# Local attention: reciprocal norm of the queries as the exponential's scale, tokens split in an own stage

### Which function is being tuned?

```python
h = shift_token(x)
q, k, v = jnp.split(h @ wqkv, 3, axis=-1)         # 8 heads of 64
q = l2norm(q) * qs
k = l2norm(k) * ksc
q, k = rotary_xpos(q, k)                          # linear in q and in k, token by token
sim = jnp.einsum('bhwid,bhwjd->bhwij', q * 8.0, k)   # QK_SCALE = 8, windows of 64, look back one
sim = jnp.where(mask, -jnp.finfo(sim.dtype).max, sim)
attn = jax.nn.softmax(sim, axis=-1)
x = x + (attn @ v) @ wo
```

### What does the change do?

The queries are no longer multiplied by their reciprocal norm. The keys still are, now as a product of half the size, and the factor 8 goes into the rotary table of the queries. The subtraction is gone: a small VectorE instruction forms minus the maximum times the reciprocal norm (nbias), and ScalarE reads the scores from PSUM, head by head (eight activations of 128x128), with the reciprocal norm as scale and nbias as bias. The transposes into banks 0 and 1 now wait for all of the previous sequence's exponentials. On ScalarE the first four exponentials stand before the raw copy and the square, the other four behind them. VectorE's addition of the sines is split in two instructions, keys first, then queries straight into rot. The transposing and splitting of the tokens gets a stage of its own (L_HT), one step ahead of the projection.

```diff
-L_OFFSET = 3
-L_AFTER_F = 4
+L_OFFSET = 2
+L_AFTER_F = 3
...
-    L_PROJ, L_ROT, L_SCORE, L_WEIGH, L_OUT = range(5)
+    L_HT, L_PROJ, L_ROT, L_SCORE, L_WEIGH, L_OUT = range(6)
...
-        F_AT.append(at + NS - 1)
+        F_AT.append(at + NS)
...
+        nbias = sb("nbias", [128, 2, HL])
...
+        def ht_bank(g):
+            return LB_QK if g == 0 else LB_HT
...
                     eng.wait_ge(l_rot.sem, after(l_rot, g))
-                    eng.wait_ge(l_sub.sem, after(l_sub, g - 1))
+                    eng.wait_ge(l_exp.sem, after(l_exp, g - 1))
...
-                    s = t - L_PROJ
+                    s = t - L_HT
...
                 def exps(c):
                     s = t - L_SCORE
                     g, b = layer * NS + s, s % 2
-                    eng.wait_ge(l_sub.sem, after(l_sub, g, c + 1))
-                    p = prob[:, b, c * CH:(c + 1) * CH, :].rearrange("p a b -> p (a b)")
-                    eng.activation(p, p, ACT.Exp, scale=SCALE_L).then_inc(l_exp.sem, 1)
+                    eng.wait_ge(l_nb.sem, after(l_nb, g))
+                    eng.wait_ge(l_pt.sem, after(l_pt, g - 2, c + 1))
+                    for i in range(CH):
+                        h = c * CH + i
+                        eng.activation(prob[:, b, h, :], ps[:, LB_S + c, i * 128:(i + 1) * 128], ACT.Exp,
+                                       bias=nbias[:, b, h:h + 1], scale=rn[:, b, 2 * i + c:2 * i + c + 1])\
+                           .then_inc(l_exp.sem, 1)
...
                 if active(L_SCORE):
                     qk_T()
-                if active(L_PROJ):
+                if active(L_HT):
                     tokens_T()
                 if active(L_WEIGH):
                     prob_T(0)
                     prob_T(1)
                 if active(L_OUT):
                     o_T()
+                if active(L_HT):
+                    high_part()
+                if active(L_SCORE):
+                    exps(0)
                 if active(L_PROJ):
-                    high_part()
                     raw_qk()
                     square_qk()
                 if active(L_SCORE):
-                    exps(0)
                     exps(1)
                 if active(L_ROT):
                     value()
...
-                    both = t1[:, b, :, :].rearrange("p a b -> p (a b)")
-                    eng.tensor_tensor(both, both, t2[:, b, :, :].rearrange("p a b -> p (a b)"), ALU.add)\
-                       .then_inc(l_add.sem, 1)
+                    eng.tensor_tensor(t1[:, b, 1, :], t1[:, b, 1, :], t2[:, b, 1, :], ALU.add).then_inc(l_add.sem, 1)
+                    eng.wait_ge(l_qkt.sem, after(l_qkt, g - 2))
+                    eng.tensor_tensor(rot[:, b, 0:INNER], t1[:, b, 0, :], t2[:, b, 0, :], ALU.add).then_inc(l_rot.sem, 1)
...
-                    eng.tensor_tensor(rot[:, b, :].rearrange("p (h d) -> p h d", d=DL),
-                                      t1[:, b, :, :].rearrange("p a (h d) -> p (a h) d", d=DL),
-                                      bc(rn[:, b, :].unsqueeze(2), [128, 2 * HL, DL]), ALU.mult)\
+                    eng.tensor_tensor(rot[:, b, INNER:2 * INNER].rearrange("p (h d) -> p h d", d=DL),
+                                      t1[:, b, 1, :].rearrange("p (h d) -> p h d", d=DL),
+                                      bc(rn[:, b, HL:2 * HL].unsqueeze(2), [128, HL, DL]), ALU.mult)\
...
-                def subtract(c):
+                def exp_bias():
                     s = t - L_SCORE
                     g, b = layer * NS + s, s % 2
-                    eng.wait_ge(l_max.sem, after(l_max, g, c + 1))
-                    eng.wait_ge(l_pt.sem, after(l_pt, g - 2, c + 1))
-                    eng.tensor_tensor(prob[:, b, c * CH:(c + 1) * CH, :],
-                                      ps[:, LB_S + c, :].rearrange("p (h k) -> p h k", k=128),
-                                      bc(top[:, b, c * CH:(c + 1) * CH].unsqueeze(2), [128, CH, 128]),
-                                      ALU.subtract).then_inc(l_sub.sem, 1)
+                    eng.wait_ge(l_max.sem, after(l_max, g))
+                    eng.wait_ge(l_rn.sem, after(l_rn, g))
+                    eng.wait_ge(l_exp.sem, after(l_exp, g - 2))
+                    eng.scalar_tensor_tensor(nbias[:, b, :].rearrange("p (c i) -> p c i", c=2),
+                                             top[:, b, 0:HL].rearrange("p (c i) -> p c i", c=2), -1.0,
+                                             rn[:, b, 0:HL].rearrange("p (i c) -> p c i", c=2), ALU.mult, ALU.mult)\
+                       .then_inc(l_nb.sem, 1)
...
                     squares()
+                    clamp()
                     cosines()
-                    clamp()
-                if active(L_PROJ):
+                if active(L_HT):
                     split_tokens()
                 if active(L_ROT):
                     add_sines()
                 if active(L_SCORE):
                     maxima(0)
                     maxima(1)
-                    subtract(0)
-                    subtract(1)
+                    exp_bias()
                 if active(L_ROT):
                     unit_norm()
...
-    ropel = np.stack([cos * scale, sin * scale, cos / scale, sin / scale], axis=1)
+    ropel = np.stack([8 * cos * scale, 8 * sin * scale, cos / scale, sin / scale], axis=1)
```

More of the change, by code:

```diff
@@ L48, in build @@
     SCALE_X = float(DX) ** -0.5
-    SCALE_L = 8.0
     ROWS = 32
@@ L204, in build @@
         l_raw, l_sq, l_v, l_ss, l_ssc, l_rn = (signal(n) for n in ("l_raw", "l_sq", "l_v", "l_ss", "l_ssc", "l_rn"))
-        l_t2, l_t1, l_rot = signal("l_t2", 2), signal("l_t1"), signal("l_rot")
-        l_add = signal("l_add")
+        l_t2, l_t1 = signal("l_t2", 2), signal("l_t1")
+        l_add, l_rot, l_nb = signal("l_add"), signal("l_rot", 2), signal("l_nb")
         l_qkt, l_qktc = signal("l_qkt"), signal("l_qktc")
-        l_s, l_max, l_sub, l_exp, l_pt, l_ptc, l_pv, l_rsum, l_o = (
-            signal(n, HL // CH) for n in ("l_s", "l_max", "l_sub", "l_exp", "l_pt", "l_ptc", "l_pv", "l_rsum", "l_o"))
+        l_s, l_max, l_pt, l_ptc, l_pv, l_rsum, l_o = (
+            signal(n, HL // CH) for n in ("l_s", "l_max", "l_pt", "l_ptc", "l_pv", "l_rsum", "l_o"))
+        l_exp = signal("l_exp", HL)
         l_ot, l_otc, l_wo = signal("l_ot"), signal("l_otc"), signal("l_wo")
@@ L415, in project_v @@
                         eng.wait_ge(x_topc.sem, after(x_topc, s))
+                    if s == NS - 1:
+                        eng.wait_ge(l_htc.sem, after(l_htc, s - NS + 2))
                     eng.matmul(ps[:, BIN, 256:384], hT[:, s % HTB, 1, :], wx[:, 2, :], start=True, stop=True)\
@@ L478, in tokens_T @@
                     if layer == 0 and s == 0:
+                        eng.wait_ge(x_q.sem, after(x_q, NS - 1))
+                    if layer == 0 and s == 1:
                         eng.wait_ge(x_topc.sem, after(x_topc, NS - 1))
                         eng.wait_ge(x_v.sem, after(x_v, NS - 2))
-                    if layer == 0 and s == 1:
+                    if layer == 0 and s == 2:
                         eng.wait_ge(x_v.sem, after(x_v, NS - 1))
-                    eng.transpose(ps[:, LB_HT, 0:128], y_all[:, s, :], ident[:, :]).then_inc(l_ht.sem, 1)
+                    eng.transpose(ps[:, ht_bank(g), 0:128], y_all[:, s, :], ident[:, :]).then_inc(l_ht.sem, 1)
                 def project(dst, b, c):
@@ L554, in prob_T @@
                     g = layer * NS + s
-                    eng.wait_ge(l_exp.sem, after(l_exp, g, c + 1))
+                    eng.wait_ge(l_exp.sem, after(l_exp, g, (c + 1) * CH))
                     eng.wait_ge(l_o.sem, after(l_o, g - 1, c + 1))
@@ L649, in expand @@
                         eng.wait_ge(wf_in, (layer + 1) * (16 * N_WF_IN))
-                        eng.wait_ge(l_sub.sem, after(l_sub, g + NS - 1))
+                        eng.wait_ge(l_exp.sem, after(l_exp, g + NS - 1))
                     if s == 1:
@@ L771, in tokens_T @@
                     H = D // 2
-                    eng.activation(hTl[0:H, b, :], ps[0:H, LB_HT, 0:128], ACT.Copy).then_inc(l_htc.sem, 1)
-                    eng.activation(hTl[H:D, b, 1:128], ps[H:D, LB_HT, 0:127], ACT.Copy).then_inc(l_htc.sem, 1)
+                    eng.activation(hTl[0:H, b, :], ps[0:H, ht_bank(g), 0:128], ACT.Copy).then_inc(l_htc.sem, 1)
+                    eng.activation(hTl[H:D, b, 1:128], ps[H:D, ht_bank(g), 0:127], ACT.Copy).then_inc(l_htc.sem, 1)
                 def prob_T(c):
@@ L903, in _ @@
             begin(eng, x_stat, x_mv, x_ve, x_norm, x_q, x_max, x_rsum, x_o, x_res,
-                  x_stat2, x_mv2, x_ve2, y_in, l_hh, l_hr, l_ss, l_ssc, l_t1, l_add, l_rot, l_max, l_sub, l_rsum, l_o, y_attn,
+                  x_stat2, x_mv2, x_ve2, y_in, l_hh, l_hr, l_ss, l_ssc, l_t1, l_add, l_rot, l_max, l_nb, l_rsum, l_o, y_attn,
                   f_stat, f_mv, f_ve, f_norm, f_hid)
@@ L1341, in rotary @@
                     eng.wait_ge(l_add.sem, after(l_add, g - 2))
```

(1 more changed line is left out.)

### What did one profiled run look like?

One profiled execution on the slowest core, in us unless ns is written; L12 is line 12 of the kernel. 1 busy time (PEld: TensorE's weight loads), 2 busy tenths in 40 slices (PEclk: granted clock), 3 DMA queues, 4 the chain that ended last, 5 costly groups with the idle time before them and its releaser, 6 DMA issues.

```text
span 1048.9 us, 32639 instructions
## 1 busy us (share of the span) xinstructions
PE 949.2 (90%) x12268; PEld 838.3 (80%) x12390; DVE 866.1 (83%) x2021; ACT 640.3 (61%) x1291; POOL 568.9 (54%) x616
## 2 busy tenths in 40 slices
PE   4899899999978999999999899789999999998998
PEld 3788788888856777777777799767777777777998
DVE  3576766677669999999999677699999999997775
ACT  2344434434437777777777566477777777775664
POOL 2444434444346766666666343367766666664553
PEclk9999999999989999999999999999999999999999
DMA  7100000000000000000000000000000000000011
GB/s 214 44 3 2 18 23 3 3 3 3 2 1 2 2 2 2 2 2 2 2 2 2 12 2 2 21 1 2 2 2 2 2 2 2 2 2 1 22 32 32
DMA packets 17754, 12.60 MB, mean 12 GB/s; under 512 B 4884, under 2 KB 16064, under 8 KB 17600
## 3 DMA queue, kind: packets, MB, share of 16 engines
q1 hardware_dynamic: 17600, 10.50, 3.7%
HBM read 8.40 MB, written 2.10 MB: 10 GB/s over the span
## 4 chain that ended last, share of the span: by engine, by line
PE 36%; POOL 36%; issue 22%; DVE 3%; ACT 1%; SPq 1%; DMA 0%; POOLq 0%; DVEq 0%
POOL t L1345 19%; POOL rn L1354 17%; PE ps L656 7%; PE ps L397 6%; PE ps L446 5%; PE ps L343 5%; PE ps L671 4%; PE ps L352 3%; DVE top L967 1%; PE ps L633 1%; PE ps L641 1%; PE ps L416 1%; PE ps L422 1%; PE ps L596 0%; PE ps L560 0%
## 5 line engine op out<-in xcount | busy, mean ns | idle before, releaser
L1345 POOL TENSOR_TENSOR t<-raw,tab 128x512 f32<-128x512 f32 x128 | 195.2, 1546 | 100.0 <-ACT raw L798 90.0
L1354 POOL TENSOR_TENSOR rn<-ssc,nhalf 128x16 f32<-128x16 f32 x64 | 188.0, 2937 | 82.4 <-DVE ssc L1102 82.3
L710 ACT ACTIVATE probX<-ps 128x1024 f32<-128x1024 f32 x64 | 65.6, 1024 | 133.2 <-PE ps L352 133.2
L798 ACT ACTIVATE raw<-ps 128x1024 f32<-128x1024 f32 x64 | 65.6, 1025 | 116.2 <-PE ps L490 116.2
L488 PE MATMUL ps<-wr,hr 128*128 128x512 f32 x192 | 87.1, 454 | 40.0 <-issue 26.0
L656 PE MATMUL ps<-hTf,w 128*128 128x128 f32 (+1 forms) x768 | 98.6, 278 | 0.0
L1224 DVE SCALAR_TENSOR_TENSOR hid<-ps,b,gate 128x128 f32<-128x128 f32 (+1 forms) x192 | 58.6, 342 | 41.7 <-PE ps L656 38.9
L352 PE MATMUL ps<-qT,kT 32*128 32x128 f32 x1024 | 92.3, 297 | 0.0
L1375 POOL TENSOR_TENSOR rstd<-ve,nhalf 128x1 f32<-128x1 f32 x64 | 36.2, 566 | 100.7 <-DVE ve L1204 100.7
L656 PEld LDWEIGHTS ps<-hTf,w 128*128 128x128 f32 (+1 forms) x768 | 88.1, 179 | 0.0
L1128 DVE TENSOR_REDUCE top<-ps 128x4 f32<-128x512 f32 x128 | 82.0, 682 | 6.2 <-PE ps L547 6.2
(11 more groups left out here) (134 smaller groups left out, 2735.5 us busy)
## 6 DMA issues: line engine op xcount, KB each, us to landing
out_dram<-x_all SPq DMA_DIRECT2D x8, 256.0 KB, 2.3
wqkv<-L_ffn_wqkv_dram SPq DMA_DIRECT2D x2, 768.0 KB, 6.8
w<-L_ffn_w_dram SPq DMA_DIRECT2D x2, 341.0 KB
x_all<-x_dram SPq DMA_DIRECT2D x1, 512.0 KB, 5.9
y_all<-ctx_dram SPq DMA_DIRECT2D x1, 512.0 KB, 7.3
wol<-L_ffn_wo_dram SPq DMA_DIRECT2D x2, 256.0 KB, 4.4
x_all<-x_dram SPq DMA_DIRECT2D x1, 256.0 KB, 3.4
y_all<-ctx_dram SPq DMA_DIRECT2D x1, 256.0 KB, 3.7
```

What stands on the lines that cost most here:

```text
L1345: eng.tensor_tensor(w[:, :, :, dst], r[:, :, :, src], bc(tab[:, 1:4:2, dst].unsqueeze(2), [128, 2, HL, H2]), ALU.mult)\
L1354: eng.tensor_tensor(rn[:, b, :], ssc[:, b, :], nhalf[:, :], ALU.pow).then_inc(l_rn.sem, 1)
```

### How long did it take before?

| what | value |
|---|---|
| time, median of 3 runs (lowest, highest) | 1051.06 us (1049.92, 1052.41) |
| the profiled execution's own time, and its span | 1050.7 us, 1048.9 us |
| busy share of the span: PE, DVE, ACT, POOL | 90%, 83%, 61%, 54% |
| stretch 360 to 440 us (local attention, 80 us): PE, DVE, ACT, POOL busy | 75.36, 79.66, 61.01, 53.41 us |
| mean granted TensorE clock | 0.988 of full speed |

### Faster or slower?

The edit cost 12.8% of the run time.

The changed kernel takes 1184.97 us (1184.67 to 1187.03), against 1050.9 us (1049.92 to 1052.41) for the kernel before in the same comparison: 134 us more, a ratio of 1.1279 with an interval of 1.1262 to 1.1296. The direction was forecast, the time lies above the forecast range.

What follows compares the result with a forecast made beforehand. The prediction took a serial loop through transposes, maxima and ScalarE's exponentials as the bound: 10.5 us a step against 8.75, so 58 x 1.75 = 101 us more (52 if milder). It gave 1145 us, between 1092 and 1168.

Steps and rivals of the forecast that it cites:

- The direction: Whole kernel: slower by over 0.2% at chance 0.90, within 0.2% at 0.03, faster by over 0.2% at 0.07.
- the relief of VectorE: Local attention: without the subtraction (1.28 us a step) and half the norm product, VectorE gets about 1.6 us of room.
- The length of the loop: Local attention step: 5.7 + 2.9 + 1.8 + 0.1 = 10.5 us, or 9.7 us in the milder case, against 8.75.
- The price of one: ScalarE in local attention: 0.46 us per exponential, some 0.10 overlapping, so 0.36 us a piece, or 0.26 in the milder case.
- What closes the loop: Local attention: the next transposes wait for all eight exponentials; before, the subtraction freed the bank some 2 us early.
- number of steps: Local attention: of 64 steps about 58 run without feed-forward work on top, losing 101 us, or 52 us if milder.
- The growth of a step: Local attention: each step counted grows by 1.75 us, or by 0.9 us in the milder case.
- The other side: Local attention: second four exponentials hide behind TensorE's other work, gaining 27 us, for 1024 us; faster by over 0.2%: 0.07.

### Why was the prediction right in its direction and wrong in its size?

**The main cause.** The change made a serial loop longer than VectorE's work: transposes, ScalarE's copy of the keys, scores, maxima, bias, four exponentials, raw copy, square, four exponentials, and the transposes of the next sequence. It lengthens a step of the local attention from 8.77 to 10.68 us, and 62 x 1.91 = 118 of the 134 us go with that. The other 16 us come from TensorE's clock, which falls to 1.2 GHz at times when TensorE idles in that loop. The 118 still hold six steps of more than 11.7 us at the ends of the layers, so up to about 8 us more may be the clock's (an estimate, 6 x 1.4 us).

The largest part of the growth is the eight exponentials with scale and bias columns from SBUF. With two wide ones in their place, waits and order unchanged, the kernel took 1076.63 us in steps of 9.27 us; with eight that had no columns, 1073.67 us in steps of 9.25 us. So taking the columns out of the changed kernel gives back 1.4 of the 1.9 us. The rest is what the serial order costs even so. With subtraction, early release, order and width of the exponentials all as before and only the rest of the change kept, the kernel took 1046.64 us in steps of 8.65 us, a little less than before the change.

**The direction, and the relief of VectorE.** The forecast said that VectorE's gain would not reach the end, because another loop is longer. That was right: VectorE's busy time fell from 866.1 to 799.4 us and the kernel lost 134.

**The length of the loop.** The forecast had 10.5 us a step at 0.36 us for each exponential; measured were 10.68 us at 0.35. The price of one was taken from an activation with two columns in another stage, 0.46 us; the exponential took 0.477. By the Trainium skill ("ScalarE: Activation LUTs", section "What ACT_TABLE_LOAD costs") an activation takes 186 ns and 0.833 ns for each element of the row, and each operand of one column adds about 93 ns; an estimate from these figures is 479 ns for 128 elements with both, and the trace agrees, with 477. The pieces without columns took 321 ns, where the same figures make 293 (an estimate). They started only 157 ns apart ((0.79 - 0.32) / 3), against 344 ns ((1.51 - 0.477) / 3) with them.

**What closes the loop.** The forecast laid it to the transposes' wait for all eight exponentials. Before, VectorE's subtraction copied the scores out of the banks early, and this early release was said to have kept the loop open. That step failed: the release doesn't open the loop. With the subtraction and the early release put back, and the eight exponentials kept, the kernel took 1183.16 us, 10.74 us a step, as good as unchanged. The wait is real in the changed kernel, where TensorE idles 2.2 us a step until the last exponential. But with the wait gone ScalarE's program order closes a loop of nearly the same length, partly because the subtraction is back in it (0.65 us): the copy of the transposed keys stands behind the exponentials, the first exponential waits for scores, maxima and subtraction that need that copy, and with four exponentials ahead of the raw copy ScalarE idles 2.09 us in the meantime. With the raw copy and the square moved ahead of all eight as well, the kernel took 1119.53 us, in steps of 9.77 us. The wait alone gains nothing, wait and order together gain 65 us; the order alone was not tried.

**The size: number of steps, and the clock.** This is what put the time above the range, which ended at 1168 us. 58 x 1.75 = 101 us were forecast, which is 1152 us, and 1145 was given as the likeliest time without a reason for the 7 us less. The growth of a step was short by 0.16 us, and the steps at the ends of the layers, left out as covered by feed-forward work, mostly grew too: 62 x 1.91 = 118 us, 17 more than forecast. The term that was missing altogether is the clock, which is the other 16. In the trace after, 17 of 62 steps are longer than 11.7 us. The mean granted clock is 0.70 to 0.92 in each of these, mostly 0.86, and 1.00 in each of the other 45. In the one looked at closely the granted clock is 0.50 for some 3.4 us, right in the transposes and scores, after TensorE had idled 2.2 us in that step and in the one before. With seven matmuls a step that only fill this idle time (26 of the 32 sequences of each layer), the stretch 360 to 600 us had a granted clock of 1.00, its steps took 10.7 us, and the whole kernel 1169.05 us: 16 us less than the changed kernel and 118 us more than the one before. The Trainium skill ("TensorE: Matmul & The Clock Gate", section "What's actually happening") says that the clock of TensorE is either 1.2 or 2.4 GHz, according to how busy it has lately been; the rows show both levels, and the filled kernel shows the cause.

**The other side.** A gain to 1024 us was held possible if the second four exponentials hid behind TensorE's work. They do not: TensorE was idle for 144.3 us ahead of the transposes, nearly all of it until the last exponential.

### What carries over to other kernels?

When a change takes work from the busiest engine and gives it to an idle one, follow the step around all engines before counting the gain: an engine that is 61% busy can have no room at all where its work stands in series, and its own program order closes a loop as firmly as a semaphore does. Look at what an engine could do while it waits (moving raw copy and square ahead of the exponentials was worth 64 us once the subtraction was back), and price a small instruction by its operands from SBUF as well as by its columns of data. An idle gap of TensorE in every step can cost more than itself, since its clock can fall and slow the part of the loop that it does own: with a gap of 2.2 us it did in 17 of 62 steps, while with the two wide exponentials, where the gap was 0.8 us, the granted clock in the stretch 360 to 600 us stayed at 1.00.

### What did the runs show of the hardware that was not expected?

- A TensorE that is idle for only 2.2 us in each 10.68 us loses its clock in every fourth or fifth step; with 1.6 us of that filled by matmuls that do nothing, it doesn't, and the kernel is 1.3% faster (1169.05 against 1184.97 us).
- The two columns cost ScalarE 0.19 us of throughput in each activation of 128x128 (starts 0.344 us apart with them, 0.157 without).
- GpSimd's power instruction on 128x16 takes 2.90 us in the kernel before and 3.81 us in the one after (median, local attention), and its rotary products 1.27 in place of 1.55 us (means of the whole run). What makes the difference was not tried. In the changed kernel it is off the loop, as the reciprocal norms are ready (522.42 us) before VectorE multiplies the keys by them (524.11 us).
